# Graph network kernel: nine of 27 edge tiles of a chunk summed on TensorE instead of seven, with the one-hots placed anew

## The chip, the core and the metric

One core of a Trainium2 chip runs the whole kernel. TensorE multiplies into PSUM, VectorE and ScalarE work on SBUF and PSUM, GpSimd here issues the indirect transfers, SyncE issues plain ones. The metric is the device time of one execution in microseconds, the median of several runs.

## The reference

Four graph layers run one after another on 3125 nodes of 64 features and 103125 edges sorted by target node, each followed by a residual sum and a layer norm. The change concerns the sums of the first two layers, which the kernel makes together:

```python
row, col = (edge_index[0], edge_index[1])          # src, dst
cdiff = jnp.abs(curvature[row] - curvature[col])[:, None]
gate = jax.nn.sigmoid(cdiff * W_curv[:, 0] + b_curv)
msg = x[col] * gate
summed = jax.ops.segment_sum(msg, row, num_segments=N)          # layer 0
cnt = jax.ops.segment_sum(jnp.ones((msg.shape[0], 1)), row, num_segments=N)
...
sums = jax.ops.segment_sum(edge_attr, src, num_segments=n_nodes)  # layer 1
```

Each edge thus gives a row of 129 numbers (64 of `msg`, 64 of `edge_attr`, a one for the count), and the rows are added by source node, which is not sorted.

## The kernel before

The program is a series of blocks: preparation (to about 216 us), the scatter stage (to about 1697 us), the node work of layers 0 and 1, five layers of gathering, and the last layer. In the scatter stage the edges are laid out on 128 partitions with 810 edges each, cut into `NCH` = 30 chunks of `TC` = 27 tiles of 128 edges. The engines run loops of their own over the chunks, two chunks to a turn, and are tied by semaphores; the order of the work on each engine is as the code writes it.

Of the 27 tiles of a chunk, `SENT` = 20 are scattered: VectorE compares a tile's source nodes with each other (`compare`, L920) and counts earlier equals (`count`, L930), so that only the first of equal nodes is sent to a true row and the others to a spare one (`index_rows`, L944 to L948, writes `to_row`). TensorE adds up equal rows of the tile with one product of `same` and `rows` (L1085), ScalarE copies the result out of PSUM into `sums` (L818), and GpSimd issues an indirect transfer that adds the 128 rows to one of `NT` = 5 tables in HBM (L1139), tables taken in turn. Before each, GpSimd waits for `sums_held` and for the last scatter to the same table (`table_done`). After the scatter number `NT` - 1 of a chunk (counted from 0) it raises `sent`, which tells that the other buffer of `sums` and `to_row` is free. VectorE waits for `sent` in `index_rows`.

The other `SUMMED` = 7 tiles are added by TensorE into `ps_node` (3072 nodes in six banks). VectorE makes for each a one-hot of 128 x 3072 (`node_hot`, L866, `sum_hots`) in a ring of `HOTS` = 2, so one-hot i waits until TensorE has used one-hot i - 2 (`sum_hot_used`). The rows are split into three bfloat16 parts (`high` and `middle` on ScalarE, L807 and L809; the rests by `leave_rest` L892 and `low_part` L899 on VectorE), so a tile takes 3 x 6 products of 512 columns (`node_products`, L1067). The last 53 nodes and the counts are done by short products (`extras`, L1052 and L1057), which wait for `low_part`. In `add_up` the node products stand three to each of the tile sums L1085, and the others follow; a `sem_inc` of `same_free` follows the sums.

TensorE's turn is: look up the source curvature of the next chunk (L1044), extras, then `add_up`. VectorE's turn is `step`: row numbers, forward fill by scans (`fill_lines`, L958), gate arguments (L970), one-hots for the look-up of the next chunk (`find`, L908, L913), comparisons, gated rows (`gated`, L980), extras, splits, counts, and `curvature` (L938, L939). One-hots 0, 1 and 2 of chunk i are made in step i, the others in step i + 1. When all chunks are done, TensorE turns `ps_node` round, SyncE writes it to a last table (L780), and the next block loads all tables and adds them (L1203).

## Time and profile before

| what | us |
|---|---|
| median of 3 runs | 6714.62 (6712.58 to 6726.57) |
| profiled execution, its time | 6723.77 |
| its span | 6722.0 |
| TensorE matmuls busy | 5639.8 (84%) |
| VectorE busy | 5393.2 (80%) |
| GpSimd busy | 4703.3 (70%) |
| ScalarE busy | 2761.8 (41%) |
| L1139 scatters, 600 | 1230.9 |
| L1067 node products, 3780 | 1019.6 |
| L866 one-hots, 210 | 224.8 |

The shares are of the whole span; the scatter stage is some 22% of it. The products overlap, so the busy time of L1067 is less than 3780 times the length of one. The chain of waits that the page follows back from the end does not reach this stage (it stops in the last layer), so what bounds the stage has to be read from the engines' timelines. A row of a timeline gives the start, the length, engine, line, operation and tiles, how many were merged, and in brackets how long the engine had been idle and what released it.

### The profile page before, as it was taken

What the parts mean: (1) busy time and instruction counts of PE and PEld (TensorE: products, weight loads), DVE (VectorE), ACT (ScalarE), POOL (GpSimd) and SP (SyncE); (2) the same over time, 40 slices, a digit from 0 to 9 for tenths busy, and PEclk for the clock granted to TensorE, in tenths of its full rate; (3) what the DMA queues carried; (4) which work ended last, traced back from release to release, by engine and by line L of the source; (5) the groups of instructions that cost most, each with busy time, mean ns of one, the idle gap of its engine ahead of it and who ended that gap; (6) DMA issues with size and microseconds to landing.
All of it is one profiled execution on the core that took longest, in us unless ns stands there. A gap on an engine that the chain in (4) does not pass through costs nothing. (4 is left out here: it accounts for less than half of the span.)

```text
span 6722.0 us, 163921 instructions
## 1 busy us (share of the span) xinstructions
PE 5639.8 (84%) x62976; PEld 4460.8 (66%) x62976; DVE 5393.2 (80%) x10292; ACT 2761.8 (41%) x2184; POOL 4703.3 (70%) x3971
## 2 busy tenths in 40 slices
PE   5488888888389997999889997999889996688985
PEld 5344445454377775777667775777667775688884
DVE  8687878776389996999789996999889996666663
ACT  0233333332145553555545553555545553233331
POOL 4488888888067775777667775777667774477772
PEclk9788888888599997999889997999989997788775
DMA  6465666564323332333323332333323332122221
GB/s 236 89 105 91 105 92 102 93 101 55 76 89 115 123 115 76 115 123 115 111 80 123 115 120 71 120 118 116 117 77 119 114 124 73 40 80 75 77 80 27
DMA packets 402565, 670.85 MB, mean 100 GB/s; under 512 B 205931, under 2 KB 283926, under 8 KB 381381
## 3 DMA queue, kind: packets, MB, share of 16 engines
q0 software_dynamic: 194912, 162.56, 15.6%
q1 hardware_dynamic: 181102, 209.58, 11.9%
q10 hardware_dynamic: 26382, 296.81, 11.0%
q8 instruction: 63, 1.03, 0.1%
q14 instruction: 106, 0.87, 0.0%
HBM read 291.40 MB, written 377.22 MB: 99 GB/s over the span
## 5 line engine op out<-in xcount | busy, mean ns | idle before, releaser
L238 POOL DMA_INDIRECT sage_edges_got<-h_rows,all_index x2550 | 2606.4, 1022 | 1069.3 <-issue 1061.3
L284 PE MATMUL sage_edges_ps_feat<-sage_edges_hots,all_parts 125*64 125x320 bf16 x45000 | 3123.1, 300 | 192.6 <-DVE sage_edges_hots L260 183.7
L284 PEld LDWEIGHTS sage_edges_ps_feat<-sage_edges_hots,all_parts 125*64 125x64 bf16 x45000 | 2569.4, 110 | 728.2 <-DVE sage_edges_hots L260 269.3
L260 DVE TENSOR_SCALAR sage_edges_hots<-all_picked_src,all_node_id 125x1280 bf16<-125x1280 f16 x3750 | 1880.0, 565 | 118.5 <-PE sage_edges_ps_feat L284 58.9
L1139 POOL DMA_INDIRECT table<-scatter_sums,scatter_to_row x600 | 1230.9, 2051 | 247.1 <-issue 124.7
L1067 PE MATMUL scatter_ps_node<-scatter_sum_hots,scatter_row_parts 128*128 128x512 bf16 x3780 | 1019.6, 408 | 169.2 <-DVE scatter_sum_hots L866 169.2
L238 POOL DMA_INDIRECT last_edges_got<-h_rows,all_index x630 | 607.6, 964 | 320.5 <-issue 320.5
L1350 ACT ACTIVATE sage_edges_both<-sage_run_max 128x1728 f32<-128x1728 f32 x150 | 496.9, 3313 | 709.2 <-DVE sage_run_max L1382 709.2
L1067 PEld LDWEIGHTS scatter_ps_node<-scatter_sum_hots,scatter_row_parts 128*128 128x128 bf16 x3780 | 385.0, 104 | 525.9 <-DVE scatter_sum_hots L866 192.0
L1353 ACT ACTIVATE sage_edges_both<-sage_run_sum 128x1728 f32<-128x1728 f32 x150 | 496.3, 3309 | 503.5 <-DVE sage_run_sum L1382 503.5
L1382 DVE TENSOR_TENSOR_SCAN sage_run_sum<-sage_edges_mask_sum,sage_edges_ps_work 128x1792 f32<-128x1792 bf16 x150 | 583.0, 3887 | 5.1
L1382 DVE TENSOR_TENSOR_SCAN sage_run_max<-sage_edges_mask_max,sage_edges_ps_work 128x1792 f32<-128x1792 bf16 x150 | 583.0, 3886 | 5.2
L271 PE MATMUL last_edges_ps_pick<-all_parts,last_edges_hots 125*128 125x192 bf16 x4500 | 447.7, 269 | 71.6 <-DVE last_edges_msg L1789 44.6
L271 PEld LDWEIGHTS last_edges_ps_pick<-all_parts,last_edges_hots 125*128 125x128 bf16 x4500 | 426.7, 108 | 89.4 <-issue 51.0
L818 ACT ACTIVATE scatter_sums<-scatter_ps_mixed 128x129 f32<-128x129 f32 x600 | 167.4, 279 | 626.6 <-PE scatter_ps_mixed L1085 626.6
L260 DVE TENSOR_SCALAR last_edges_hots<-all_picked_src,all_node_id 125x768 bf16<-125x768 f16 x750 | 296.4, 433 | 144.3 <-PE last_edges_ps_pick L271 129.8
L1344 ACT ACTIVATE sage_edges_ps_work<-sage_edges_got 128x1088 f32<-128x1088 f32 x150 | 314.8, 2099 | 151.3 <-DMA sage_edges_got<-h_rows,all_index 151.3
L1085 PEld LDWEIGHTS scatter_ps_mixed<-scatter_rows,scatter_same 128*128 128x128 f32 x1200 | 258.0, 215 | 111.6 <-ACT scatter_sums L818 17.8
L1337 ACT ACTIVATE sage_edges_mask_max<-all_keep_big 128x1792 bf16 (+1 forms) x150 | 254.6, 1698 | 109.2 <-ACT sage_edges_both L1353 109.1
L866 DVE TENSOR_SCALAR scatter_sum_hots<-scatter_col_id,all_src_c 128x3072 bf16<-128x3072 f16 x210 | 224.8, 1070 | 91.4 <-PE scatter_ps_node L1067 84.6
L1085 PE MATMUL scatter_ps_mixed<-scatter_rows,scatter_same 128*128 128x129 f32 x1200 | 255.2, 298 | 0.0
L1339 ACT ACTIVATE sage_edges_mask_sum<-all_keep 128x1792 bf16 (+1 forms) x150 | 252.3, 1682 | 0.0
(347 smaller groups left out, 5028.3 us busy)
## 6 DMA issues: line engine op xcount, KB each, us to landing
scan_rows<-sage_edges_both ACTq DMA_DIRECT2D x150, 1728.0 KB
all_picked_src<-by_tile SPq DMA_DIRECT2D x180, 320.0 KB
sage_edges_got<-h_rows,all_index POOLq DMA_INDIRECT x2550
first_rows<-prep_zero SPq DMA_DIRECT2D x30, 877.5 KB
scatter_filled<-first_rows SPq DMA_DIRECT2D x30, 877.5 KB, 15.6
scatter_rows<-in_edge SPq DMA_DIRECT2D x30, 864.0 KB, 6.2
sum_rows<-last_edges_both ACTq DMA_DIRECT2D x30, 864.0 KB
scatter_tile_hi<-hi_by_tile SPq DMA_DIRECT2D x30, 843.8 KB
```

The source lines that it names most:

```text
L238: pool.indirect_dma_start(got[:, k, i, :], None, rows, bass.IndirectOffsetOnAxis(ap=index[:, k, i:i + 1], axis=0)).then_inc(self.gathered[ ...
L260: nc.vector.tensor_scalar(hots[:, (k * NA + a) % RING, :], tile_src[0:NB, k, PICKED - self.xt:PICKED, :].rearrange("b t e -> b (t e)"), no ...
L271: ins = nc.tensor.matmul(ps_pick[:, k % buffers, j // PAIR, j % PAIR * 3 * D:(j % PAIR + 1) * 3 * D], hots[:, (k * NA + a) % RING, j * P:( ...
L284: return nc.tensor.matmul(ps_feat[side * D:(side + 1) * D, q, 0:SPAN], parts[:, a, s, :], hots[:, (k * NA + a) % RING, at:at + SPAN], star ...
L1067: ins = nc.tensor.matmul(ps_node[:, p, :], row_parts[:, k, i, s, :], sum_hots[:, (k * SUMMED + i) % HOTS, p * 512:(p + 1) * 512], start=Fa ...
L1085: nc.tensor.matmul(ps_mixed[:, j % 2, BESIDE:BESIDE + RW], same[:, k, j, :], rows[:, k, j, :], start=True, stop=True).then_inc(summed, 1)
L1139: pool.indirect_dma_start(tables[at % NT], bass.IndirectOffsetOnAxis(ap=to_row[:, k, i:i + 1], axis=0), sums[:, k, i, :], None, compute_op ...
L1337: nc.scalar.activation(mm3, bc(keep_big[:, bass.ds(i, 1), :], [P, D, W1]), ACT.Copy).then_inc(masks, 1)
L1344: nc.scalar.activation(in3[:, :, 1:1 + source_rows.tp], got[:, k, :, :].rearrange("p t f -> p f t"), ACT.Copy).then_inc(source_rows.used[k ...
L1350: nc.scalar.activation(both[:, :, 0:D].rearrange("p t f -> p f t"), max3[:, :, 1:W1], ACT.Copy).then_inc(rows_ready, 1)
L1353: nc.scalar.activation(both[:, :, D:2 * D].rearrange("p t f -> p f t"), sum3[:, :, 1:W1], ACT.Copy).then_inc(rows_ready, 1)
L1382: v.tensor_tensor_scan(out[:], mask[:], turned, 0.0, keeps, joins).then_inc(scanned, 1)
```

## The change

`SUMMED` goes from 7 to 9 and `SENT` with it from 20 to 18; `NT` goes from 5 to 4. A chunk now has 162 node products of 512 columns instead of 126, and nine one-hots. One-hots 3 to 8 of the chunk before stand in a step, one of them ahead of `index_rows`; the comparisons are cut in two halves with a one-hot between.

```diff
-NT = 5
-SUMMED = 7
+NT = 4
+SUMMED = 9
 SENT = TC - SUMMED
...
-                    def compare(c, k):
-
-                        dve.wait_ge(same_free, c + 1)
-                        for i in range(SENT):
+                    def compare(c, k, i0, i1):
+
+                        if i0 == 0:
+                            dve.wait_ge(same_free, c + 1)
+                        for i in range(i0, i1):
...
-                        ins.then_inc(same_made, 1)
+                        if i1 == SENT:
+                            ins.then_inc(same_made, 1)
...
                     def step(i, k, q, link, first=False, last=False):
+                        def before_hot(j):
+                            if not first:
+                                node_hot(i - 1, 1 - k, j)
+
+                        before_hot(3)
                         index_rows(i, k, q, link)
                         fill_lines(i, link)
-                        if not first:
-                            node_hot(i - 1, 1 - k, 3)
+                        before_hot(4)
                         gate_arguments(i, k, link)
-                        if not first:
-                            node_hot(i - 1, 1 - k, 4)
+                        before_hot(5)
                         if not last:
                             find(i + 1, 1 - k, link, first)
-                        if not first:
-                            node_hot(i - 1, 1 - k, 5)
+                        before_hot(6)
                         if not last:
-                            compare(i + 1, 1 - k)
-                        if not first:
-                            node_hot(i - 1, 1 - k, 6)
+                            compare(i + 1, 1 - k, 0, SENT // 2)
+                        before_hot(7)
+                        if not last:
+                            compare(i + 1, 1 - k, SENT // 2, SENT)
+                        before_hot(8)
                         gated(i, k)
```

On VectorE, where one step ends and the next begins, the order before (from the sum of the curvature look-up on; `sent` guards `to_row`, `nodesum_hot_used` is the ring of one-hots):

```order
L938 TENSOR_TENSOR scatter_picked<-scatter_picked,scatter_hot_lo 128x675 [waits nodesum_pick_held]
L84 REGISTER_ALU
L939 TENSOR_REDUCE scatter_curv_src<-scatter_picked 128x27 [waits wchain]
L944 TENSOR_SCALAR scatter_dup<-scatter_dup 128x20 [waits src_pick_used]
L84 REGISTER_ALU
L945 REGISTER_ALU [waits wchain]
L945 SCALAR_TENSOR_TENSOR scatter_diff<-all_src_f,scatter_spare,scatter_dup 128x20
```

And in the changed kernel, to the write of the row numbers:

```order
L940 TENSOR_TENSOR scatter_picked<-scatter_picked,scatter_hot_lo 128x675 [waits nodesum_pick_held]
L84 REGISTER_ALU
L941 TENSOR_REDUCE scatter_curv_src<-scatter_picked 128x27 [waits wchain]
L865 REGISTER_ALU [waits src_pick_used]
L866 ISA [waits nodesum_hot_used]
L866 TENSOR_SCALAR scatter_sum_hots<-scatter_col_id,all_src_c 128x3072
L946 TENSOR_SCALAR scatter_dup<-scatter_dup 128x18
L84 REGISTER_ALU
L947 REGISTER_ALU [waits wchain]
L947 SCALAR_TENSOR_TENSOR scatter_diff<-all_src_f,scatter_spare,scatter_dup 128x18
...
L950 TENSOR_TENSOR scatter_to_row<-all_src_f,scatter_diff 128x18 [waits sent0]
```

A one-hot with its wait for the ring now stands between L941 (L939 before) and the row numbers.

The second place is VectorE from its last one-hot of a step to the gated rows and the one-hots of the extras. Before:

```order
L866 ISA [waits nodesum_hot_used]
L866 TENSOR_SCALAR scatter_sum_hots<-scatter_col_id,all_src_c 128x3072
L980 TENSOR_TENSOR scatter_rows<-scatter_gate,scatter_fill_out 128x3x64 [waits same_free,gate_ready]
L980 TENSOR_TENSOR scatter_rows<-scatter_gate,scatter_fill_out 128x3x64
L980 TENSOR_TENSOR scatter_rows<-scatter_gate,scatter_fill_out 128x64
L980 TENSOR_TENSOR scatter_rows<-scatter_gate,scatter_fill_out 128x3x64 x6
L980 TENSOR_TENSOR scatter_rows<-scatter_gate,scatter_fill_out 128x2x64
L875 ISA [waits nodesum_extra_used]
L875 TENSOR_TENSOR scatter_rest_hot<-scatter_col_id,all_src_c 128x371
```

In the changed kernel, from the last comparison of the first half on:

```order
L921 TENSOR_SCALAR scatter_same<-scatter_tile_src,all_src_c 128x128
L865 REGISTER_ALU
L866 ISA [waits nodesum_hot_used]
L866 TENSOR_SCALAR scatter_sum_hots<-scatter_col_id,all_src_c 128x3072
L921 ISA
...
L866 ISA [waits nodesum_hot_used]
L866 TENSOR_SCALAR scatter_sum_hots<-scatter_col_id,all_src_c 128x3072
L982 TENSOR_TENSOR scatter_rows<-scatter_gate,scatter_fill_out 128x3x64 [waits same_free,gate_ready]
L982 TENSOR_TENSOR scatter_rows<-scatter_gate,scatter_fill_out 128x3x64 x8
L875 ISA [waits nodesum_extra_used]
L875 TENSOR_TENSOR scatter_rest_hot<-scatter_col_id,all_src_c 128x477
```

A one-hot has come between the two halves of the comparisons, the gated rows have nine pieces instead of ten, and the one-hot of the rest has 477 columns instead of 371.

## Rows read from the trace of the kernel before

**Rows 1.** Timeline of GpSimd, one chunk: start us, length us, ..., [idle before <-releaser].

```profile
820.65 8.71 POOL L1139 DMA_INDIRECT table<-scatter_sums,scatter_to_row  x1 [0.30 <-issue]
...
835.92 1.55 POOL L1139 DMA_INDIRECT table<-scatter_sums,scatter_to_row  x1 [0.30 <-issue]
...
847.91 1.55 POOL L1139 DMA_INDIRECT table<-scatter_sums,scatter_to_row  x1 [0.30 <-DMA table<-scatter_sums,scatter_to_row]
```

**Rows 2.** Timeline of VectorE, the same chunk.

```profile
800.75 0.18 DVE L948 TENSOR_TENSOR scatter_to_row<-all_src_f,scatter_diff 128x20 int32<-128x20 f32 x1 [6.98 <-POOLq L1143]
...
816.37 4.16 DVE L920 TENSOR_SCALAR scatter_same<-scatter_tile_src,all_src_c 128x128 f32<-128x128 f16 x20
820.44 1.01 DVE L866 TENSOR_SCALAR scatter_sum_hots<-scatter_col_id,all_src_c 128x3072 bf16<-128x3072 f16 x1
821.37 3.99 DVE L980 TENSOR_TENSOR scatter_rows<-scatter_gate,scatter_fill_out 128x192 f32<-128x192 f32 x10
...
825.70 1.10 DVE L877 TENSOR_TENSOR scatter_hot_hi<-all_count_h,all_src_hi 128x875 bf16<-128x875 bf16 x1
826.68 1.25 DVE L892 TENSOR_TENSOR scatter_rows<-scatter_rows,scatter_row_parts 128x384 f32<-128x384 f32 x3
...
828.95 1.23 DVE L899 TENSOR_TENSOR scatter_row_parts<-scatter_rows,scatter_row_parts 128x384 bf16<-128x384 f32 x3
...
838.44 1.17 DVE L866 TENSOR_SCALAR scatter_sum_hots<-scatter_col_id,all_src_c 128x3072 bf16<-128x3072 f16 x1 [2.76 <-PE scatter_ps_node L1067]
...
844.49 0.17 DVE L944 TENSOR_SCALAR scatter_dup<-scatter_dup 128x20 f32<-128x20 f32 x1 [3.01 <-issue]
...
848.15 0.18 DVE L948 TENSOR_TENSOR scatter_to_row<-all_src_f,scatter_diff 128x20 int32<-128x20 f32 x1 [3.06 <-POOLq L1143]
```

**Rows 3.** Timeline of TensorE, the same chunk.

```profile
825.40 2.19 PE L1044 MATMUL scatter_ps_mixed<-all_curv_part,scatter_turned_hot 125*128 125x25 bf16 x81
...
830.24 1.13 PE L1057 MATMUL scatter_ps_mixed<-scatter_rest_hot,scatter_row_parts 128*128 128x53 bf16 x21 [2.23 <-DVE scatter_row_parts L899]
...
837.47 0.81 PE L1067 MATMUL scatter_ps_node<-scatter_sum_hots,scatter_row_parts 128*128 128x512 bf16 x3
...
838.34 0.81 PE L1067 MATMUL scatter_ps_node<-scatter_sum_hots,scatter_row_parts 128*128 128x512 bf16 x3
...
853.99 1.46 PE L1067 MATMUL scatter_ps_node<-scatter_sum_hots,scatter_row_parts 128*128 128x512 bf16 x3 [5.06 <-DVE scatter_sum_hots L866]
...
859.10 13.96 PE L1067 MATMUL scatter_ps_node<-scatter_sum_hots,scatter_row_parts 128*128 128x512 bf16 x63
```

**Rows 4.** The scatters of line 1139, their landing over the stage.

```profile
DMA to landing us min/median/max: 3.2/3.8/15.7
```

**Rows 5.** Timelines of TensorE and VectorE, another chunk.

```profile
547.30 0.72 PE L1057 MATMUL scatter_ps_mixed<-scatter_rest_hot,scatter_row_parts 128*128 128x53 bf16 x21 [2.20 <-DVE scatter_row_parts L899]
...
553.16 1.02 DVE L866 TENSOR_SCALAR scatter_sum_hots<-scatter_col_id,all_src_c 128x3072 bf16<-128x3072 f16 x1 [0.42 <-PE scatter_ps_node L1067]
```

**Rows 6.** Line 948 of all chunks; timelines from the last one on; SyncE's waits.

```profile
L948 DVE TENSOR_TENSOR scatter_to_row<-all_src_f,scatter_diff x30: 178/179/181, 246.6 to 1610.6; 128x20 int32<-128x20 f32 x30
...
1637.08 0.72 PE L1057 MATMUL scatter_ps_mixed<-scatter_rest_hot,scatter_row_parts 128*128 128x53 bf16 x21 [1.93 <-DVE scatter_row_parts L899]
...
1670.95 1.47 PE L1105 MATMUL scatter_ps_node<-all_zero_h 128*128 128x512 bf16 x6
...
SPq L751 <- DMA table<-scatter_rows: 7.3, 1, 7.3
SPq L751 <- PEq L751: 6.9, 1, 6.9
...
1740.73 10.63 DVE L1203 TENSOR_TENSOR nodes_acc<-nodes_acc,nodes_part 125x3225 f32<-125x3225 f32 x3 [0.84 <-DMA nodes_part<-table]
```

**Rows 7.** Timeline of GpSimd, 1239 to 1259 us.

```profile
1239.84 4.57 POOL L1139 DMA_INDIRECT table<-scatter_sums,scatter_to_row  x1 [0.30 <-issue]
...
1248.44 9.65 POOL L1139 DMA_INDIRECT table<-scatter_sums,scatter_to_row  x1 [0.30 <-issue]
```

More of the change, by code:

```diff
@@ L1016, in _ @@
                     find(0, 0, link, True)
-                    compare(0, 0)
+                    compare(0, 0, 0, SENT)
                     link(count(0, 0, 0, SENT))
```

## The prediction

> **What bounds it now.** The change touches only the scatter stage (30 chunks, from about 220 us to 1697 us), so I read that stage and its successor and leave the rest alone. First the timelines of GpSimd, VectorE and TensorE over one chunk, then the waits, then the end of the stage. I write S for the moment at which VectorE writes the row numbers of a chunk (L948).
>
> One chunk lasts from 800.75 to 848.15 us, 47.4 us [rows 2]. GpSimd never rests in it: at 847.91 its fifth scatter of the chunk starts, and 0.24 us later VectorE, idle for 3.06 us, may go on [rows 1, 2]. So VectorE runs at GpSimd's pace. Of GpSimd's 47.4 us the 20 scatters take 20 x 1.86 us at their shortest (1.56 us and 0.30 us of gap, [rows 1]), 37.2 us. One scatter takes 8.71 us [rows 1], 7.1 us too long; it begins 0.7 us before VectorE's products of two SBUF tiles (821.37, L980) and ends 0.4 us after VectorE's gap before L899 at 828.95 [rows 2]. Some 3 us more are small delays beside other VectorE work.
>
> TensorE waits for the one-hot of the fourth summed tile (5.06 us at 853.99, [rows 3]), since VectorE makes it only behind its wait for GpSimd. What does TensorE set? The ring of one-hots has two places: the third one-hot (838.44, [rows 2]) is made 0.1 us after TensorE has finished tile 0, whose last products start at 837.47, ahead of the group at 838.34 [rows 3].
>
> **The change, part by part.**
>
> Two scatters fewer per chunk: 2 x 1.86 = 3.7 us off GpSimd. The long block grows with VectorE's work from L980 to L899: L980 in 9 pieces instead of 10 (-0.1), one-hots for the rest and counts 9/7 of their length (L877 1.10 us and its neighbour of half that, +0.4), the subtraction L892 in three full pieces (+0.3): +0.6. Two more one-hots delay the scatters beside them: this has no row of its own; at least 0, at most 2 x 1.01 us [rows 2], and I take 0.5, since most scatters beside a one-hot are only 0.2 to 0.5 us long over 1.56. GpSimd alone would then need 47.4 - 3.7 + 0.6 + 0.5 = 44.8 us a chunk.
>
> The Trainium skill (SBUF: State Buffer, section "Who interferes with whom") says that a two-port `tensor_scalar` shuts GpSimd out for its whole length, while a `tensor_tensor` disturbs only GpSimd's reads, not its writing of descriptors. By that rule the block would not grow and each added one-hot would cost its full 1.01 us: 47.4 - 3.7 + 2.0 = 45.7 us. The trace speaks against the second half: the 8.71 us lie on the `tensor_tensor` rows [rows 1, 2].
>
> Four tables instead of five: a scatter now waits for the landing of the one four before it. The median landing is 3.8 us, the longest 15.7 [rows 4]; four scatters take at least 7.4 us. Only the blocked one is near: the fourth behind it starts 835.92 - 820.65 = 15.3 us later [rows 1]. Cost 0 to 0.4 us, on GpSimd alone. I take 0.
>
> VectorE from S to the subtraction that frees TensorE's extras (L899 done, L1057 starts: 830.24 - 800.75 = 29.5 us, [rows 2, 3]). Now five one-hots stand before L980 instead of four: +0.93 (820.44 to 821.37, [rows 2]). Comparisons 18 for 20: 4.16/20 x 2 = -0.4. L980 -0.1, longer L875/L877 +0.4, L892 +0.3, ScalarE's middle part 9/7 of 0.95 us +0.3, L899 in three full pieces +0.25. Sum +1.65: S + 31.15.
>
> From there TensorE: 27 instead of 21 rest products (1.13/21 each, +0.3), then the first tile. From the start of L1057 to the third one-hot it took 8.2 us at 830.24 and 5.86 us at 547.30 [rows 2, 3, 5]; the second is the shortest of 29 chunks, the longest is 8.5, the mean 7.4. The spread is the clock: at 5.86 TensorE came out of its small products at 2.4 GHz (21 of them in 0.72 us, against 1.13 at 830.24). So tile 0 is done at S + 31.15 + 0.3 + 7.4 = S + 38.85.
>
> **The moved one-hot is the heart of it.** It no longer waits for GpSimd, but it still waits for its ring place, that is for tile 1 to be done: 18 products later, six groups of three with a tile sum, 0.87 us each (838.34 over 837.47, and so on), 5.2 us: S + 44.05. And the row numbers are now queued behind it on VectorE. One-hot 0.93, then L944, L945 and L948 with hand-overs, about 0.75: the next S is at S + 45.75. In every second chunk, such as this one, VectorE closes its loop there and stands for 3.01 us without a releaser (844.49, [rows 2]); that lay under the wait for GpSimd till now. Tile 0 + 3.04 us to the end of L939 (844.49 - 3.01 - 838.44, [rows 2]) + 3.01 is 0.85 us after tile 1: S + 46.6 there. The mean is 46.2.
>
> Is TensorE done by then? After tile 1 it has 5.2 us of tile 2, two more sums and the rest of tile 3 (4.4 us), then five tiles of 18 x 0.22 us (63 products in 13.96 us at 859.10, [rows 3]). It starts tile 4 about 7.5 us after the next S; by VectorE's order and lengths one-hot 4 is there at 5.7, 5 at 12.4 (TensorE waits about 1 us), 6, 7 and 8 in time at 15.7, 18.6 and 21.3. Tile 8 ends near S + 28.1, look-ups (2.19 us, [rows 3]) and counts take it to S + 30.9, 0.3 us before L1057 is free. So TensorE is nearly full too, the 5 us wait is gone, and three engines lie at 44.8 to 46.2.
>
> **Sum.** Rows of before: S goes from 246.6 to 1610.6 [rows 6], 1364.0 us: 28 periods of 47.4 and a first step of 36.8, which has no one-hots of a chunk before it and which the ring wait lengthens by 4. First S to last S: 40.8 + 28 x 46.2 = 1334.4 against 1364.0: -29.6. The end: L1057 at S + 31.15 instead of 26.5 (1637.08 - 1610.6), since there the fifth one-hot waits for TensorE; from it to the closing products 33.9 us (1670.95, [rows 6]) + 36 products x 0.217 - 2 sums x 0.22 + 0.3 = 41.5; then 18 us more to the landing of the node sums (SyncE waited 7.3 us for them) and some 1.5 to the next block: S + 92.2. Before it was S + 86.2 with GpSimd last (SyncE's second wait of 6.9 us). So +6.0. Stage: -23.6 us. The next block loads five tables instead of six: its third addition still waits for a table at 1740.73, 44 us after the block began, so one sixth of that is 7 us at best, and one addition of 3.54 us (10.63/3, [rows 6]) goes; 3.5 to 11, I take 9. The zeroing of one table less at the start lies under VectorE's counting: 0. Total -32.6 us: span 6722.0 to 6689.4. The profiled execution's time is 1.8 us above its span and 9.2 above the median of the runs, 6714.6; against that median I predict 6682.
>
> **Rivals.**
>
> A, GpSimd stays the bound. If TensorE, with less idle time, stays at 2.4 GHz through its small products, tile 0 is done 1.5 us earlier (5.86 for 7.4) and the row numbers would be free at about 44.7; then GpSimd's 44.8 or so decides, with every second chunk at 45.2: 45.0, which is 28 x 1.2 = 34 us less: 6648. For it: the idle 5 us and most of the 2.2 us before L1057 go. Against: the small products themselves remain, and 28 of 29 chunks took over 5.86.
>
> B, slower: scatters get caught once more per chunk. Twice in before a scatter began just as VectorE began its one-hot with the look-up comparisons behind it, and took some 4.5 us [rows 7]; the blocked one after it then took 9.65 instead of 8.7. That is 3.0 + 0.95 = 3.95 us per chunk. GpSimd now would start each chunk on the first tile sum, so its phase to VectorE would be the same in each chunk, and bad or good in all. Then its period is 44.8 + 3.95 = 48.75, 2.55 over 46.2: +71, 6753. It costs nothing until GpSimd loses over 1.4 us a chunk, and is slower than before from 1.65 us + 1.2. The window is about 0.4 us of a 1.86 us pitch.
>
> C, the change doesn't do what it says: one-hot 3 ahead of the wait only moves the wait, and with TensorE colder than now (8.4 us to tile 0) or only half of B, the period is 47.2 to 47.5: 6710 to 6718, no change.
>
> D, by the skill's port rule GpSimd needs 45.7: still under 46.2, the time stays.
>
> **Chances.** Forecast (periods 45.6 to 46.8, 6665 to 6699): 0.50. A: 0.19. C: 0.20. B: 0.09. Something else slower: 0.02. Two runs of this kernel can be told apart at about 0.2%, 13 us. Faster than that bound (under 6701): 0.50 + 0.19 and a little of C, 0.71; same: 0.18; slower: 0.11. The range takes in A and nearly all of C: 6647 to 6716.
>
> **What would show it.** Right: one-hot 3 released by TensorE, not by itself; the wait of the row numbers for GpSimd near 0; periods that alternate by about 1 us; TensorE's wait of 5 us gone, some 1 us before tile 5; GpSimd released by ScalarE's first tile sum, idle 1 to 2 us per chunk; the stage ended by the node sums. Wrong: the row numbers still wait for GpSimd (A, or B if a second scatter of over 4 us stands in each chunk); TensorE's first tile slower than 8 us (C); GpSimd waiting for a table.

## The result and the profile after

The changed kernel takes 6632.83 us (median of 4 runs, 6630.49 to 6639.04), the one before 6719.66 (median of 4 beside them, 6712.58 to 6726.57): ratio 0.9875, 95% interval 0.9862 to 0.9888. That is 87 us off, where 33 were forecast, and outside the range. The profiled execution took 6630.49 us, its span is 6628.7.

First the step that repeats, line 950 (948 before), in all chunks; columns: shortest, middle and longest length in ns, first and last start in us.

```profile
L950 DVE TENSOR_TENSOR scatter_to_row<-all_src_f,scatter_diff x30: 177/178/179, 246.7 to 1530.0; 128x18 int32<-128x18 f32 x30
```

From the first S to the last it is 1283.2 us; [rows 6] had 1364.0. So 80.8 us of the gain lie here, and 29.6 were forecast. The first step is 40.05 us and the 28 periods (from one S to the next) are 44.40 in the mean: 25 of them 44.2 to 44.5, three 45.1 to 45.4. Those three are the ones in which L950 waits for GpSimd, 0.9 to 1.3 us each.

VectorE over the chunk 819.51 to 863.75, and the end of the step ahead of it:

```profile
812.60 1.28 DVE L866 TENSOR_SCALAR scatter_sum_hots<-scatter_col_id,all_src_c 128x3072 bf16<-128x3072 f16 x1 [0.99 <-PE scatter_ps_node L1073]
...
814.89 0.86 DVE L941 TENSOR_REDUCE scatter_curv_src<-scatter_picked 128x27 f32<-128x675 f32 x1
817.82 1.09 DVE L866 TENSOR_SCALAR scatter_sum_hots<-scatter_col_id,all_src_c 128x3072 bf16<-128x3072 f16 x1 [2.07 <-PE scatter_ps_node L1073]
...
819.51 0.18 DVE L950 TENSOR_TENSOR scatter_to_row<-all_src_f,scatter_diff 128x18 int32<-128x18 f32 x1
...
841.05 3.90 DVE L982 TENSOR_TENSOR scatter_rows<-scatter_gate,scatter_fill_out 128x192 f32<-128x192 f32 x9
...
849.39 1.50 DVE L899 TENSOR_TENSOR scatter_row_parts<-scatter_rows,scatter_row_parts 128x384 bf16<-128x384 f32 x3 [0.30 <-ACT scatter_row_parts L809]
...
856.96 1.02 DVE L866 TENSOR_SCALAR scatter_sum_hots<-scatter_col_id,all_src_c 128x3072 bf16<-128x3072 f16 x1 [1.00 <-PE scatter_ps_node L1073]
...
862.16 1.02 DVE L866 TENSOR_SCALAR scatter_sum_hots<-scatter_col_id,all_src_c 128x3072 bf16<-128x3072 f16 x1 [2.31 <-PE scatter_ps_node L1073]
```

The wait for GpSimd of [rows 2] is gone: L950 has no bracket. The fourth one-hot is released by TensorE, with the loop's end ahead of it (817.82, idle 2.07) and without (862.16, idle 2.31). So the loop's end costs nothing that shows.

TensorE in the same chunk:

```profile
832.02 2.33 PE L1073 MATMUL scatter_ps_node<-scatter_sum_hots,scatter_row_parts 128*128 128x512 bf16 x10 [0.94 <-DVE scatter_sum_hots L866]
...
847.57 2.19 PE L1050 MATMUL scatter_ps_mixed<-all_curv_part,scatter_turned_hot 125*128 125x25 bf16 x81
849.62 0.67 PE L1058 MATMUL scatter_ps_mixed<-scatter_hot_lo,scatter_hot_hi 128*125 128x25 bf16 x9
850.94 0.88 PE L1063 MATMUL scatter_ps_mixed<-scatter_rest_hot,scatter_row_parts 128*128 128x53 bf16 x27 [0.65 <-DVE scatter_row_parts L899]
851.66 1.45 PE L1073 MATMUL scatter_ps_node<-scatter_sum_hots,scatter_row_parts 128*128 128x512 bf16 x6
```

The idle 5.06 us of [rows 3] have become 0.94, and the 2.23 ahead of the rest products 0.65. The six products at 851.66 take 1.45 us, 0.22 each for the later ones: TensorE comes out of its small products at 2.4 GHz. From 850.94 to the third one-hot at 856.96 it is 6.02 us, and 6.01 to 6.04 in each of the 28 chunks; before it was 7.48 in the mean of 28, and under 6.3 in one.

The same in the view of stretches, of after and then of before; columns: stretch, its length, busy us (and instructions) of TensorE, its weight loads, VectorE, ScalarE and GpSimd, granted clock, DMA share, GB/s.

```profile
400.00:1550.00 1150.00, 1107.42 (x8170) 633.13 (x8169) 1024.07 (x3350) 396.96 (x711) 1000.83 (x465) 1.00 0.60 97
```

```profile
400.00:1550.00 1150.00, 950.70 (x6726) 563.12 (x6723) 918.02 (x3289) 378.46 (x715) 1002.78 (x484) 0.88 0.61 99
```

And for the 3 us behind the start of the rest products, again after and then before: the granted clock is 1.00 (2.4 GHz) in the one and 0.50 (1.2 GHz) in the other.

```profile
851.00:854.00 3.00, 3.00 (x38) 1.84 (x39) 3.00 (x20) 1.27 (x5) 2.70 (x2) 1.00 0.53 132
```

```profile
831.00:834.00 3.00, 3.00 (x17) 1.53 (x14) 3.00 (x20) 0.99 (x4) 2.39 (x3) 0.50 0.51 135
```

GpSimd in the same chunk:

```profile
828.92 1.66 POOL L1145 DMA_INDIRECT table<-scatter_sums,scatter_to_row  x1 [0.30 <-issue]
830.88 4.57 POOL L1145 DMA_INDIRECT table<-scatter_sums,scatter_to_row  x1 [0.30 <-issue]
...
843.72 5.88 POOL L1145 DMA_INDIRECT table<-scatter_sums,scatter_to_row  x1 [0.30 <-issue]
```

The blocked scatter now starts 2.67 us after L982, not ahead of it, and is 5.88 long instead of 8.71; both end 0.2 to 0.4 us behind VectorE's gap before L899 [rows 1, 2]. The blocked one is 5.88 in 18 of the 28 chunks and up to 7.96 in the other ten. A second one of 4.57 stands in 24 chunks. What GpSimd needs by itself is thus, as an estimate from this chunk, 47.4 - 3.7 - (8.71 - 5.88) + (4.57 - 1.56) = 43.9 us; the lengths of all its scatters with 0.30 us for each add up to 44.0 a chunk.

The end of the stage: TensorE's closing products; SyncE's waits; the sums of the tables. A row of waits has the total, how often, and the longest, in us.

```profile
1602.66 1.47 PE L1111 MATMUL scatter_ps_node<-all_zero_h 128*128 128x512 bf16 x6
```

```profile
SPq L751 <- DMA table<-scatter_rows: 6.1, 1, 6.1
SPq L751 <- PEq L751: 0.2, 1, 0.2
```

```profile
1656.78 14.18 DVE L1209 TENSOR_TENSOR nodes_acc<-nodes_acc,nodes_part 125x3225 f32<-125x3225 f32 x4 [52.32 <-DMA nodes_part<-table]
```

The closing products start 41.3 us after the last rest products (41.5 forecast). SyncE now waits for the node sums and then only 0.2 us for the engines, 6.9 before [rows 6]. The next block starts at 1621.4, S + 91.4, and its additions end at 1670.96, 141.0 us after the last S; before 140.8. In all the span is 93.3 us shorter: 80.8 in the chunks, about 0 from there to the additions' end, and 12.9 behind it, in code that did not change. A second profiled execution of the changed kernel (below) has a span of 6634.9, with 83.2 in the chunks and nothing behind the additions, so those 12.9 are not the change's: they belong to one execution.

### The profile page after: what moved, and what is told of

Same layout as the page of the kernel before. It is cut to its first block and busy times, and to the rows that moved or that the text cites. A ratio compares the mean times of both kernels' runs of the same rounds, so it can differ in the third digit from the quotient of the medians.

```text
span 6628.7 us, 165926 instructions
## 1 busy us (share of the span) xinstructions
PE 5751.1 (87%) x64176; PEld 4500.6 (68%) x64176; DVE 5450.6 (82%) x10141; ACT 2759.6 (42%) x2124; POOL 4626.4 (70%) x3910
## 5 line engine op out<-in xcount | busy, mean ns | idle before, releaser
L1145 POOL DMA_INDIRECT table<-scatter_sums,scatter_to_row x540 | 1153.3, 2136 | 238.0 <-issue 127.2
L1073 PE MATMUL scatter_ps_node<-scatter_sum_hots,scatter_row_parts 128*128 128x512 bf16 x4860 | 1149.2, 380 | 27.3 <-DVE scatter_sum_hots L866 27.3
L1073 PEld LDWEIGHTS scatter_ps_node<-scatter_sum_hots,scatter_row_parts 128*128 128x128 bf16 x4860 | 471.7, 98 | 481.9 <-DVE scatter_sum_hots L866 41.6
L271 PE MATMUL last_edges_ps_pick<-all_parts,last_edges_hots 125*128 125x192 bf16 x4500 | 451.2, 270 | 71.6 <-DVE last_edges_msg L1795 44.6
L866 DVE TENSOR_SCALAR scatter_sum_hots<-scatter_col_id,all_src_c 128x3072 bf16<-128x3072 f16 x270 | 285.6, 1058 | 144.1 <-PE scatter_ps_node L1073 137.3
L818 ACT ACTIVATE scatter_sums<-scatter_ps_mixed 128x129 f32<-128x129 f32 x540 | 150.7, 279 | 326.0 <-PE scatter_ps_mixed L1091 326.0
L1091 PEld LDWEIGHTS scatter_ps_mixed<-scatter_rows,scatter_same 128*128 128x128 f32 x1080 | 203.4, 190 | 86.4 <-issue 12.6
L1451 POOL DMA_INDIRECT sage_agg<-scan_rows,all_end_row x125 | 133.9, 1071 | 161.5 <-POOLq L1321 125.0
```

The lines of the kernel that those rows point to most:

```text
L271: ins = nc.tensor.matmul(ps_pick[:, k % buffers, j // PAIR, j % PAIR * 3 * D:(j % PAIR + 1) * 3 * D], hots[:, (k * NA + a) % RING, j * P:( ...
L866: v.tensor_scalar(sum_hots[:, (k * SUMMED + i) % HOTS, :], col_id[:, 0:FULL * 512], src_c[:, bass.ds(c * TC + (SENT + i), 1)], None, ALU.i ...
L1073: ins = nc.tensor.matmul(ps_node[:, p, :], row_parts[:, k, i, s, :], sum_hots[:, (k * SUMMED + i) % HOTS, p * 512:(p + 1) * 512], start=Fa ...
L1145: pool.indirect_dma_start(tables[at % NT], bass.IndirectOffsetOnAxis(ap=to_row[:, k, i:i + 1], axis=0), sums[:, k, i, :], None, compute_op ...
```

## Experiments

The periods are means of 28 chunks; "third" is from the start of the rest products to the third one-hot (7.48 before, 6.02 in the changed kernel), and "warm" says in how many of the 28 it is under 6.3, which is where the products behind the small ones run at 2.4 GHz; the other chunks are called cold. The two columns are left empty for a ring of three one-hots, where the third doesn't wait for tile 0. Each ratio is to the kernel before on the same chip.

| run | median us | ratio, 95% interval | period | third | warm |
|---|---|---|---|---|---|
| order_only | 6704.95 | 0.9980 (0.9968 to 0.9991) | 46.78 | 7.76 | 0 |
| nine_old_order | 6734.13 | 1.0021 (1.0010 to 1.0032) | 47.70 | 6.26 | 23 |
| gap_before | 6663.80 | 0.9926 (0.9897 to 0.9955) | 45.14 | 7.33 | 0 |
| fill_before | 6720.18 | 1.0001 (0.9990 to 1.0012) | 47.30 | 7.07 | 6 |
| late_low | 6753.81 | 1.0045 (1.0025 to 1.0066) | 48.11 | 7.86 | 2 |
| rows_first | 6674.66 | 0.9922 (0.9893 to 0.9950) | 45.89 | 6.96 | 9 |
| gap_after | 6672.34 | 0.9918 (0.9889 to 0.9947) | 45.50 | 6.45 | 19 |
| ring3 | 6614.59 | 0.9832 (0.9804 to 0.9861) | 43.82 | | |
| after_again | 6638.03 | 0.9874 (0.9857 to 0.9890) | 44.31 | 6.02 | 28 |
| idle_wait | 6658.41 | 0.9899 (0.9883 to 0.9916) | 45.28 | 6.36 | 21 |
| tables3 | 6679.68 | 0.9927 (0.9910 to 0.9943) | 46.17 | 6.42 | 20 |
| ring3_gap | 6589.54 | 0.9798 (0.9782 to 0.9814) | 42.83 | | |
| after_shift | 6665.16 | 0.9917 (0.9900 to 0.9934) | 45.41 | 6.41 | 20 |
| after_four | 6650.21 | 0.9891 (0.9873 to 0.9908) | 44.90 | 6.25 | 23 |
| ring3_gap_four | 6582.53 | 0.9792 (0.9775 to 0.9808) | 42.61 | | |

### The two halves of the change

order_only is the kernel before with the new order of VectorE (7 tiles, 20 scatters, 5 tables); nine_old_order has the new numbers with the old order, its one-hots 6 to 8 behind the comparisons.

> The kernel before (7 summed tiles, 20 scattered, 5 tables) with the new order of VectorE alone: one-hot 3 ahead of the row numbers, comparisons in two halves. Theory (GpSimd bounds the kernel before, so its 20 scatters have to become fewer): TensorE's wait of 5 us for one-hot 3 goes, the period from one write of row numbers to the next stays 47 to 48 us with VectorE still waiting for GpSimd, and the time is that of before within 10 us. Rival (the order alone is the gain, since TensorE was the bound): period under 45.5, at least 50 us faster.

> Nine summed tiles, 18 scattered and four tables, with VectorE in the old order (row numbers and fill first, one-hots 6, 7 and 8 together behind the comparisons). Theory: VectorE stands before one-hot 8 until TensorE is through tile 6, so the rest products start near 34.5 us after the row numbers instead of 31.4, the period is 46.5 to 47.5 instead of 44.4, and TensorE idles over 1 us before tiles 3 to 6: 60 to 90 us slower than the changed kernel, close to the kernel before. Rival (fewer scatters are the whole gain, the order nothing): period 44.4, 6633 us.

The order alone gives 0.2%, the numbers alone cost 0.2% (101 us slower than the changed kernel, where 60 to 90 were expected), both give 1.25%. With the order alone VectorE still waits for GpSimd:

```profile
DVE scatter_to_row L950 <- POOLq L1147: 86.1, 26, 5.7
```

With nine tiles in the old order GpSimd sits idle 5 to 13 us a chunk (9.6 in the mean), the rest products start 35.8 us after S instead of 31.45, and the row numbers wait for nobody but the loop:

```profile
572.35 0.18 DVE L944 TENSOR_SCALAR scatter_dup<-scatter_dup 128x18 f32<-128x18 f32 x1 [4.44 <-issue]
```

23 of its 28 chunks are warm already, though TensorE waits about 3.5 us for a one-hot, 30 us ahead of the rest products, in every second chunk. Right ahead of them it idles 0.8 us in the mean; in order_only it is 2.6, and no chunk is warm. So the warm chunks come with the nine tiles, and the order turns them into time. How much of that time is the order's is not told apart from the loop's end: in the old order 4.1 to 4.6 us of it stand open in every second chunk, while in the changed kernel it lies under the wait for tile 1.

### What blocks the scatter

gap_before opens one gap on VectorE behind the gated rows, in the kernel before:

```diff
                         gated(i, k)
+                        dve.wait_ge(rows_made, i + 1)
```

> The kernel before with one wait of VectorE for its own gated rows, behind L980 and ahead of the one-hots of the extras: it makes VectorE's queue run dry once in the stretch in which one scatter takes 8.7 us. Theory (GpSimd is shut out while VectorE's instructions with two SBUF inputs follow each other without a gap, and gets in at a gap): the 8.7 us scatter becomes one of about 5.5 and one of about 3.5, a chunk is 1.5 to 2 us shorter, 40 to 60 us in all. Rival (the long scatter has a cause of its own, or a gap of 0.2 us is too short): 8.7 us scatters stay, no change.

GpSimd and then VectorE of gap_before:

```profile
796.53 6.12 POOL L1140 DMA_INDIRECT table<-scatter_sums,scatter_to_row  x1 [0.30 <-issue]
802.95 2.17 POOL L1140 DMA_INDIRECT table<-scatter_sums,scatter_to_row  x1 [0.30 <-issue]
```

```profile
797.25 3.96 DVE L980 TENSOR_TENSOR scatter_rows<-scatter_gate,scatter_fill_out 128x192 f32<-128x192 f32 x10
801.35 0.55 DVE L875 TENSOR_TENSOR scatter_rest_hot<-scatter_col_id,all_src_c 128x371 bf16<-128x371 f16 x1
```

A wait that leaves VectorE empty for 0.14 us (801.21 to 801.35) shortens the scatter from 8.71 to 6.12 us and the period from 47.41 to 45.14: 53 us with one line. That GpSimd bounded the kernel before is shown by it. The Trainium skill (SBUF — State Buffer, section "Who interferes with whom") has it that a `tensor_tensor` with both inputs in SBUF disturbs GpSimd's reads and not its writing of descriptors. A scatter also reads its row numbers from SBUF (`scatter_to_row` in its rows), so a block beside `tensor_tensor` rows doesn't contradict this, though the prediction took it to; no run tells apart whether the reading or the writing is held up. What the traces show is that the block outlives single instructions: the scatter beside L980 to L899 doesn't end between two of them, but only behind VectorE's next gap, in three kernels (8.71, 5.88 and 6.12 us). In idle_wait, late_low and after_shift, too, each scatter of over 4 us ends 0.2 or 1.1 to 1.2 us behind such a gap.

### What sets TensorE's clock

fill_before repeats the count products four more times in the kernel before, so that small products fill the idle 2.2 us ahead of the rest products. late_low does the reverse in the changed kernel: a fill of an unused buffer delays L899 (room for it comes from a smaller scratch buffer and two more hand-overs, which ring3 has too).

```diff
+                        for _ in range(4):
+                            for i in range(SUMMED):
+                                nc.tensor.matmul(ps_count, hot_hi[:, i, :], hot_lo[:, k, SENT + i, :], start=(i == 0),
+                                                 stop=(i == SUMMED - 1))
```

```diff
+                        v.memset(pad[:], 0.0)
                         low_part(i, k)
```

> The kernel before with TensorE's count products of the extras made five times over, about 2.2 us of small products where it waited 2.2 us for the last split. Theory of the clock (small products without an idle stretch behind them keep TensorE at 2.4 GHz): the first tile takes 6.0 us instead of 7.4 from the rest products to the third one-hot; the time stays as before, since GpSimd bounds it. Rival (the small products themselves let the clock fall): still 7 to 8.5 us.

> The changed kernel with some 1.6 us of filling a scratch tile on VectorE ahead of the last split (and the output of the counts in a third of its room, which adds two hand-overs of 0.2 us). The rest products start some 2 us later after the row numbers (33.4 us), and TensorE idles 2.3 us or more before them instead of 0.65. Theory of the clock (the kernel before lost 1.4 us in each chunk because small products and idle time together lasted about 5 us, where they now last 3.5): the first tile takes 7.4 us again instead of 6.0, and the period is 44.4 + 2.0 + 1.4 = 47.8 us, 6725 us or so. Rival (the clock was kept down by the 5 us wait for one-hot 3, which is not there): 6.0 us stay, the period is 46.4, about 6690 us.

TensorE of fill_before, then of late_low:

```profile
590.58 2.01 PE L1056 MATMUL scatter_ps_mixed<-scatter_hot_lo,scatter_hot_hi 128*125 128x25 bf16 x28
592.74 1.13 PE L1061 MATMUL scatter_ps_mixed<-scatter_rest_hot,scatter_row_parts 128*128 128x53 bf16 x21 [0.16 <-DVE scatter_row_parts L899]
593.69 2.28 PE L1071 MATMUL scatter_ps_node<-scatter_sum_hots,scatter_row_parts 128*128 128x512 bf16 x6
```

```profile
805.40 2.19 PE L1059 MATMUL scatter_ps_mixed<-all_curv_part,scatter_turned_hot 125*128 125x25 bf16 x81
...
809.90 1.40 PE L1072 MATMUL scatter_ps_mixed<-scatter_rest_hot,scatter_row_parts 128*128 128x53 bf16 x27 [1.78 <-DVE scatter_row_parts L900]
```

In fill_before the idle time is down to 0.16 us here (0.4 in the mean), and yet the six products behind take 2.28 us, 1.45 in the changed kernel: 22 of 28 chunks are cold. Its theory, that small products without idle time keep TensorE at 2.4 GHz, is thus refuted. In late_low the idle time grew from 0.65 to 1.78, 26 of 28 chunks are cold, and the period grows by 3.7: 1.5 until the rest products, 1.8 until the third one-hot, the rest at the loop's end. So small products in the place of the idle time don't bring the clock back in most chunks, and 1.1 us more of idle time ahead of the rest products cost 1.8 more on the clock. The rival, that the 5 us wait for the fourth one-hot had kept TensorE cold, falls: that wait is not there in late_low, and in 14 of its 26 cold chunks TensorE's wait before tile 5 is 1.0 us or less, as in the changed kernel. But the stretch ahead of the rest products is not the whole of it, since rows_first (below) has 19 cold chunks with 0.7 us of idle time there. The size was missed: 6725 was forecast, and it is 6754.

### The loop's end on VectorE

rows_first puts the row numbers ahead of the fourth one-hot, as they were; gap_after puts the gap into the changed kernel.

> The changed kernel with one edit undone: the row numbers (and so the wait for GpSimd) stand ahead of one-hot 3 again, but the fill stays behind it. Theory (since GpSimd is near its own bound of 43.9 us and one-hot 3 waits for tile 1 in any case, its place ahead of the row numbers is worth nothing): the small instructions of the row numbers go under the wait for tile 1, the period is 43.9 to 44.3, the time 6620 to 6635 us, and TensorE's wait of 5 us does not come back. Rival (that place is what removed the 5 us wait): period over 46, at least 50 us slower.

> The changed kernel with the wait behind the gated rows. Theory (VectorE and TensorE set the period of 44.3, GpSimd only now and then): GpSimd's time falls by 1.5 to 2 us a chunk and it idles by as much more; the few periods of 45.1 to 45.4 go; VectorE loses 0.1 to 0.2 us a chunk. Time within 8 us of the changed kernel. Rival (GpSimd is still the bound): 40 to 55 us faster, as in the kernel before.

Both were expected to be as fast as the changed kernel or faster, and are 0.4% to 0.5% slower, though GpSimd idles 3.1 us (rows_first) and 6.3 us (gap_after) a chunk in the mean. Two things differ. In every second chunk VectorE stands 4.1 to 4.6 us (rows_first) and 3.1 to 3.4 (gap_after) at the loop's end, which the changed kernel never shows; and 19 and 9 of the 28 chunks are cold. Is that the gap, or where the loop's code lies? idle_wait has a wait at the same place that is long met (one instruction more a chunk, no gap), and after_shift leaves the loop as it is and puts four tiny instructions ahead of it:

```diff
                         gated(i, k)
+                        if not first:
+                            dve.wait_ge(rows_made, i)
```

```diff
+                    for j in range(4):
+                        v.memset(idle[:, j:j + 1], 0.0)
                     with dve.Fori(0, NCH // 2 - 1) as g:
```

> The changed kernel itself, once more, as the standard beside which the other three of this job are read: 6628 to 6640, T 44.4 in the steady part. It also asks whether its warm TensorE is a habit of the kernel or of one execution. The clock theory (the small products of a chunk end soon enough in this kernel) expects 6.01 from the rest products to tile 0's release in all of the steady chunks, as in the first profile, and the time within 0.2%. The rival (the chip or its temperature decided) expects some of them at 7.4, and a time 15 to 40 above the first.

> The changed kernel with one wait more on VectorE behind the gated rows, at the place where the gap stood in the 40-us-slower kernel, but on the count of the chunk before, which has long been reached: two instructions more in the loop, and no queue that drains. First theory: the slower time of the kernel with the gap came from where the loop's code ends up (its back edge took 3.15 to 3.40 there and at most 2.07 in the changed kernel) and from the clock (7.4 in place of 6.0 in 11 chunks). Then this one has the long back edge too, +1.1 in every second chunk or about +16, and, if the later one-hots also leave TensorE idle a little longer, up to 15 more of the clock: 6648 to 6670. Rival: the gap itself, by delaying the rest of VectorE's list, made the loss; then this one runs as the changed kernel, 6628 to 6640, with an edge of at most 2.3. On GpSimd both expect the 5.88 scatter to stay as it is in the changed kernel, unless a satisfied wait opens the door as well (then 2.7 as with the gap).

> The changed kernel with four tiny fills of an unused column ahead of VectorE's loop of the scatter stage: they run once (under 1 us in all) and move the loop's code by four instructions; the loop itself is untouched. Theory 'place': how long VectorE's back edge takes depends on where the loop's code lies, and the changed kernel happens to lie well (edge at most 2.07 to 2.3, under TensorE's ring wait). Moved by four instructions it may take 3.1 to 3.4, as in six other variants: T 45.3, 6655 to 6670, with some chunks at 7.4. Theory 'length': it was the two instructions more in the body that made the edge 3.1; then this one runs as the changed kernel, 6628 to 6645, T 44.3 to 44.4.

The changed kernel repeats (6638, 28 of 28 warm). The fourth one-hot at the loop's end, in idle_wait and in after_shift; it stands behind a sum that ended at 644.90 and at 822.91:

```profile
648.02 1.02 DVE L866 TENSOR_SCALAR scatter_sum_hots<-scatter_col_id,all_src_c 128x3072 bf16<-128x3072 f16 x1 [3.13 <-PE scatter_ps_node L1075]
```

```profile
826.05 1.02 DVE L867 TENSOR_SCALAR scatter_sum_hots<-scatter_col_id,all_src_c 128x3072 bf16<-128x3072 f16 x1 [3.15 <-PE scatter_ps_node L1076]
```

The profile puts both down to TensorE, but TensorE's tile was done in time for an idle of 2.3, as in the chunks without the loop's end (2.31 in all three kernels). idle_wait is 20 us slower than after_again, with intervals that just overlap. The same loop, four instructions further on (after_shift), is 27 us slower than after_again (0.43% of before, with intervals that don't touch). Of the 30.7 us that its 28 periods add up to, about 14 x 0.95 are the loop's end itself and 8 x 1.4 are cold chunks; the rest is mostly three chunks in which TensorE was cold already ahead of the small products (1.5 to 2.0 us each). So the theory that the code's place decides holds, and the theory that the length of the body does falls. tables3 (below), whose body has the same instructions in the same place, agrees: at most 2.33 us at the loop's end, as in the changed kernel. In idle_wait and after_shift each cold chunk is one in which TensorE had waited 1.7 to 2.4 us before tile 5, the work that the late row numbers push back; but not each such chunk is cold. Why some are and some not is open.

The Trainium skill (Advanced Engine Details and Errata, sections "ISA Cache" and "Control Flow Timing") says that an engine other than TensorE keeps two lines of 256 instructions, and that a compare-and-branch takes about 108 ns. The trace has 379 instructions of VectorE in two chunks, so by the first rule the body fits into two lines or needs three, as its place has it, which is what after_shift looks like. The second figure is not the whole price of a loop's end here, as the 3.1 to 4.6 us measured show. That the loading of a line is what takes them is argued and not shown: where the lines begin was not measured.

after_four has VectorE's body four chunks long, seven loop ends for fourteen:

> The changed kernel with VectorE's loop body of four chunks in place of two: 7 back edges, not 14; the order of the work is the same. In the changed kernel the edge hides under the ring wait of the third one-hot (2.07 to 2.3 of idle with it and without), so by that reading half of the edges gone bring nothing: 6628 to 6645. If the longer body's edge takes 3.1 to 3.4 (its length or its place), it shows in seven chunks: +1.0 each and 1.4 in some for the clock, 6636 to 6655. Rival: the edge is not hidden but costs the 0.85 in every second chunk that the prediction gave it, then 7 x 0.85 = 6 less, 6622 to 6632.

It is 12 us slower, though the two intervals overlap (0.9873 to 0.9908 and 0.9857 to 0.9890). Its trace shows more than its time: the longer body stands 3.2 to 3.6 us at its end (chunks of 45.3 to 45.6, the others 44.2 to 44.6, but for those behind its five cold ones). This agrees with a loop's end that is hidden in the changed kernel and shows in this one.

### The number of tables

tables3 is the changed kernel with `NT = 3`. By the prediction's term of nothing for the tables it was expected at 6624 to 6632 us, with 6645 or more as the rival.

> The changed kernel with three tables, everything else as it is. The prediction has the fourth table at nothing in the stage: a chunk's scatters rotate over the tables, and each waits for the one three or four before it to land. 2.14 a scatter and a landing of 3.2 to 3.8 leave three tables enough in the stream. Expected by it: T 44.4 unchanged, the nodes block 3.5 to 5 shorter (one table less to read and to add), so 6624 to 6632. Rival: the last scatters of a chunk land late (15.7 us was seen), three tables make GpSimd wait in every chunk, and since GpSimd needs 43.9 of the 44.4, a wait of over 0.5 shows: T 45 or more, 6645 or more.

It is 42 us slower. GpSimd's waits over 400 to 1550 us and VectorE's for it, in tables3, then GpSimd's for a landing in the changed kernel:

```profile
POOL table L1145 <- DMA table<-scatter_sums,scatter_to_row: 68.9, 70, 2.6
DVE scatter_to_row L950 <- POOLq L1149: 35.3, 15, 5.1
```

```profile
POOL table L1145 <- DMA table<-scatter_sums,scatter_to_row: 16.5, 46, 0.9
```

GpSimd idles about 3.3 us a chunk beyond the usual 0.30, in the changed kernel 0.4 to 0.6, and VectorE waits for it again in over half of the chunks. Against after_again 28 x 1.86 = 52 us are lost, of which its eight cold chunks have about 11; 12 come back after the last S, where one table less is added. The fourth table earns its place; that the fifth did not is what the prediction had said.

### Faster versions

ring3 has a ring of three one-hots, ring3_gap the gap as well, ring3_gap_four also the body of four chunks.

```diff
-HOTS = 2
+HOTS = 3
```

> The changed kernel with three places in the ring of one-hots (and the counts' output in a third of its room). Theory: one-hot 3 no longer waits for tile 1, the row numbers come about 2 us earlier, and then GpSimd decides: period 43.9 to 44.2, VectorE waits for GpSimd again in most chunks, 5 to 15 us faster than the changed kernel. Rival (the ring is no limit): same within 5 us and no wait for GpSimd.

> A ring of three one-hots and the gap together: a try at the fastest. The ring alone gave 6614.6, with T 43.8 and VectorE waiting for GpSimd 2 to 5.7 us in every second chunk, so GpSimd bounds it. The gap made GpSimd 1.4 to 3 shorter a chunk where it bounded. If the two add up, T falls by 0.5 to 1.5 to what VectorE or TensorE then allow (TensorE's products are about 42.5 a chunk): 6580 to 6605. Rival: as in the changed kernel with the gap, the clock is lost in some chunks and the back edge shows, and the time goes up to 6620 to 6660.

> The fastest so far (ring of three, gap: 6589.5) with VectorE's body of four chunks. There the chunks alternate between 44.5 and 41.3, and the trace puts the 3.2 on the back edge, which no ring wait covers any longer (3.12 to 3.38 idle with no releaser). With seven edges fewer: 7 x 3.2 = 22 less, 6562 to 6572, with three chunks of 41.3 to one of 44.5. Rival: something with a period of two chunks makes the alternation (the two halves of a buffer, GpSimd's tables): then it stays, and the time is 6585 to 6595.

ring3 gains 0.42% on the changed kernel, and GpSimd bounds it again: VectorE waits for it 11 times between 400 and 1550 us, up to 5.7 us, scatters of over 6.4 us stand in 20 of 28 chunks, and ones of 4.6 in 12. With the gap GpSimd has slack and the time is 6589.5, 48.5 us under after_again on the same chip. The body of four brings 0.06% more (the intervals overlap), where 22 us were expected. The view of stretches of ring3_gap says why:

```profile
400.00:1550.00 1150.00, 1138.56 (x8273) 657.56 (x8378) 1037.53 (x3371) 403.32 (x732) 922.02 (x487) 1.00 0.58 97
```

TensorE is busy for 1138.6 of 1150 us at a clock of 1.00. Its queue covers the loop's end, and the alternation of 44.5 and 41.3 us in VectorE's steps is evened out behind it. What is left there is TensorE's own work.

## Why the prediction was wrong

**Which step failed.** The sum had 28 periods of 46.2; they were 44.40, 50 us less, and that is all of the miss of 54 us (87 for 33) but for some 5. Two terms of the period were too large, and a run moves each of them:

- Rest products to the third one-hot, 7.7 forecast (the mean of before plus 0.3), 6.02 measured: -1.7. The text had seen that the spread was the clock, and named a TensorE that stays at 2.4 GHz as rival A, at 0.19, since 28 of 29 chunks had not; but by the prediction's own working the change takes away most of the 2.2 us that TensorE idled there. late_low loses the clock again with 1.1 us of that idle time put back (26 of 28 chunks cold), and fill_before shows that small products in its place don't keep it (22 of 28 cold). What else has a part in it is open: in rows_first 19 chunks are cold with 0.7 us of idle time.
- The loop's end, 0.85 in every second chunk, measured 0: -0.4. In after_shift, the same loop at another place, it is there, 0.8 to 1.5. This term could not be read from the trace of before: it hangs on where the code lies.

Against them stand S to the rest products, 31.45 for 31.15, and three short waits for GpSimd of about 1 us (+0.1 a period): +0.4. 46.2 - 1.7 - 0.4 + 0.3 + 0.1 = 44.5.

**Was it rival A, then?** In its mechanism yes, in its price no: it stopped at 45.0, because GpSimd was put at 44.8 and the loop's end stayed in. GpSimd needs 43.9. Its block did not grow by 0.6 but shrank by 2.8 in 18 of the 28 chunks, since a scatter starts later against L982; and rival B's 4.57 us scatter did come, in 24 chunks, where B was given one in ten. The two errors nearly cancel. B's price, 71 us slower, fell with the 9.65 us scatter that never came.

**What held.** The fourth one-hot is released by TensorE, and the wait of the row numbers for GpSimd is gone but for 3.3 us in all. TensorE's 5 us are gone, with 0.94 left before tile 5 (1 forecast); tile 1 is 5.2 us behind tile 0; the first step is 40.05 (40.8). The stage ends at S + 91.4 (92.2), with SyncE waiting for the node sums. The block behind it won 5.0 us, not 9: its additions still wait for the last table. Four tables in place of five cost nothing: over 400 to 1550 us GpSimd's waits for a landing are 16.5 us, 16.1 before.

**What was not forecast**: periods that don't alternate, and GpSimd idle 0.4 us a chunk and not 1 to 2.

**Rival C** (no change) would have needed a colder TensorE; late_low shows that this was near: the rest products 1.5 us later after S, 1.1 of them idle on TensorE, and the kernel is slower than before. **Rival D**, GpSimd at 45.7, is refuted by the 44.3 us periods.

## What to carry to other kernels

Where a row's length falls into two groups by TensorE's clock, ask what the change does to TensorE's idle time ahead of that row, and forecast one group or the other, not the mean. A loop's end on a fed engine can cost 3 to 4.6 us or nothing, depending on where the code lies; when an edit of no work moves the time, move the same loop by a few instructions before believing in the edit. Where GpSimd bounds, look for its longest scatter and give VectorE one short wait inside the block that it stands beside, but only there: in a kernel that GpSimd doesn't bound the same line gains nothing.

## What the runs showed of the hardware

A scatter beside an unbroken run of VectorE instructions ended 0.2 to 1.4 us behind VectorE's next gap, and a gap of 0.14 us was enough (gap_before). A wait that is already met is no gap (the long scatter of idle_wait stays at 5.88). The jump back at the end of VectorE's loop of two chunks took 3.0 to 3.7 us in most of the kernels, 4.1 to 4.6 in two (rows_first, nine_old_order), and 2.07 or less in the changed one; four instructions ahead of the loop decided between the last and 3.15. And TensorE's granted clock was 0.50 behind its small products in the kernel before (831 to 834 us) and 1.00 in the changed one (851 to 854 us), where it had idled 2.2 and 0.65 us ahead of the rest products; with most of the 2.2 us filled by count products it still came out at 1.2 GHz in 22 of 28 chunks, and in rows_first, with 0.7 us, in 19 of 28.
